# Keys and queries of the first attention: one evacuation by ScalarE, the split on GpSimd, and maxima one step later

## Chip, cores and metric

The kernel runs on the 8 cores of one Trainium2 chip. Each core computes a quarter of the tokens of one batch element's output; the cores don't talk to each other. The metric is the device time of the slowest core, in microseconds.

## What is computed

A macaron of two layers on x of shape (2, 2048, 128). The change touches only the attention of layer 0, the second line of the sum:

```python
x = L0_attn_x
x = x + 0.5 * _L0_ffn_ref(_layernorm(x), ...)
x = x + _L0_attn_ref(_layernorm(x), L0_attn_w_qkv, L0_attn_b_qkv, L0_attn_w_o, L0_attn_b_o)
x = x + 0.5 * _L0_ffn_ref(_layernorm(x), ...)
x = x + 0.5 * _L1_ffn_ref(...)      # 16 experts, two of them per token
x = x + _L1_attn_ref(...)
x = x + 0.5 * _L1_ffn_ref(...)

def _L0_attn_ref(x, w_qkv, b_qkv, w_o, b_o):    # S = 4, H = 16 heads of d = 8
    qkv = _skiparse_1d_single(x @ w_qkv + b_qkv, S)   # token n goes to sequence n % 4: 512 tokens each
    q, k, v = heads(split(qkv))
    probs = softmax(einsum('bhqd,bhkd->bhqk', q, k) / sqrt(d))
    return reverse(einsum('bhqk,bhkd->bhqd', probs, v)) @ w_o + b_o
```

## The kernel before

Operands of the large products are held as pairs of float16, a high part and a low part, and a product is three matmuls (high by high, high by low, low by high; the helper split3, lines 313 to 315). The attention's own scheme for keys and queries is different: a head has 8 channels and a set of 32 partitions, in which the projection writes the channels three times (the weights are laid out three times, the fourth copy is zero). On one of the copies the key is to be the high part, on the others the low part, and so on, so that one matmul over 32 partitions gives the exact product of the split operands. PART holds, for each partition, a 0 or 1 that says whether the high part is wanted there. LO0 is the biased projection times that 0 or 1, rounded to float16; the operand is the biased projection less LO0, again in float16. Heads come in groups of four (4 x 32 partitions), and a group of heads on one of the four sequences is a unit: 16 units, U0.

One loop over steps n sets the order of the whole first layer on each engine (layer0_pe, layer0_act, layer0_dve, layer0_pool). A step issues one slice of the feed-forward part: the gate and up projections of step n (WG, WU), and the down projection (WD) of step n - 4. Between these stand the pieces of the attention; a = n - ATT_AT is the attention's own step, UT = 8 steps make a unit, and `unit_at(a, ahead)` gives the unit and its position for a piece that runs so many steps ahead. ATT_AT = 67, so the scores run in steps 67 to 194. In the order of TensorE's queue a step is:

1. the gate projection (L313 to L315, WG), into bank G;
2. att0_pairs_pe: the scores S of two heads (L1433, waiting for the exponentials of the step before), then the transposed scores for the row maxima of a later unit, again two heads (L1439, waiting for the maximum of the step before), then, in four steps of eight, the weighted sum of V (L1451);
3. the up projection (WU);
4. att0_first_pe: the key projection of the unit 2 ahead (at position k=1), transposes, norms;
5. the down projection (WD);
6. att0_second_pe: the query projection (at the same position, q=1) and the V projection (v=2).

Both pairs use the heads that `pair_heads(t)` names, (2, 3) for an odd position and (0, 1) for an even one; head j sits on partitions 32j to 32j+31. The scores go by their position t, the maxima by their own position pos = (a + MLEAD0) % 8. The four results go to four different banks.

ScalarE does SG (tanh of the gate, L633), the exponentials P (L1527), HH (the high part of H, L642) and evacuations; VectorE does the maxima MX (L1570), MT (L1577, the maxima of a unit scaled and laid out for a transpose, at position m_nm=3 one unit ahead), SG times gate (L698), H (L712) and the rest; GpSimd does HL (L669), the low part of H, for the down projection of three steps later, and the rstd of the norms.

One PSUM bank, C_BANK, serves all the small pieces of the attention and the norms by turns. `claim_c(pe, freed, value)` makes TensorE wait, before it writes the bank, for the semaphore that the previous user named. For the key projection that semaphore is klo (KA0 written, by VectorE from the bank), for the query projection qlo (QA written, the same).

Of the kernel before, what the change touches and what calls it, by code (L numbers as in the profile page):

```python
# [29 lines left out]
P = 128  # L30
BATCH, SEQ, C = 2, 2048, 128
STRIDE = 4
GT = SEQ // STRIDE
# [19 lines left out]
HPU = 4  # L53
# [6 lines left out]
def program(nc, d):  # L60
    ctx = ExitStack()
    with ctx:
# [41 lines left out]
        NB = sb("NB", [P, 1])  # L104
        ID32 = sb("ID32", [P, P])
        ID16 = sb("ID16", [P, P], F16)
        BQL = sb("BQL", [P, H0 // HPU])
        BKL = sb("BKL", [P, H0 // HPU])
        MASK4 = sb("MASK4", [P, HPU, 4])
        PART = sb("PART", [P, 4])  # L110
        SEL = sb("SEL", [P, PAIRS, 2, I1], F16)
# [75 lines left out]
        MT = sb("MT", [P, TG, P], F16, only0)  # L187
        KA0 = sb("KA0", [P, 4, GT], F16, only0)
        LO0 = sb("LO0", [P, 2, GT], F16, only0)
        V0 = sb("V0", [P, 4, TG, HPU, 32], F32, only0)  # L190
        only0.close()
        P1 = sb("P1", [P, 4, GT], F32, only1)
# [170 lines left out]


        PIECES_AT, BEFORE_ATT = 30, 51
        DERIVED = 6

        def constants_dve(v, n):

            if n == 1:  # L370
                for k in (WQ0[0], WQ0[1], WK0[0], WK0[1]):
                    nc.vector.memset(k[:, :, :, 3, :], 0.0).then_inc(c["pad"], 1)
                nc.vector.memset(BQ0[:, :], 0.0).then_inc(c["pad"], 1)
                nc.vector.memset(BK0[:, :], MSC).then_inc(c["pad"], 1)
                nc.vector.memset(BDR[:, :], 0.0).then_inc(c["pad"], 1)
                nc.vector.memset(BD[1][:, :], 0.0).then_inc(c["pad"], 1)
            if n == 3:
                nc.vector.memset(SEL[:, :, :, :], 0.0).then_inc(c["pad"], 1)
                nc.vector.memset(MASK4[:, :, :], 1.0).then_inc(c["pad"], 1)
                nc.vector.memset(MT1[:, :, :], 0.0)  # L380
                nc.vector.memset(S16[:, :, :], 0.0).then_inc(c["s16"], 1)
            if n == PIECES_AT:
                v.wait_ge(ld_w, 16 * N_LDW)
                v.wait_ge(ld_c, 16 * N_LDC)
                v.wait_ge(c["pool"], 4)
                nc.vector.tensor_scalar(BU1[:, :], BU[:, :], 1.0, None, ALU.add).then_inc(c["derived"], 1)
                nc.vector.tensor_scalar(BGA[:, :], BG[:, :], ALPHA, None, ALU.mult).then_inc(c["derived"], 1)
                nc.vector.tensor_scalar(BDR[:, :], BDR[:, :], ALPHA, None, ALU.mult).then_inc(c["derived"], 1)
                nc.vector.reduce_sum(PART[:, :], MASK4[:, :, :].rearrange("p j r -> p r j"), AX.X)\
                    .then_inc(c["derived"], 1)  # L390
                v.wait_ge(c["derived"], DERIVED - 2)
                nc.vector.tensor_scalar(BQL[:, :], BQ0[:, :], PART[:, 2:3], None, ALU.mult).then_inc(c["derived"], 1)
                nc.vector.tensor_scalar(BKL[:, :], BK0[:, :], PART[:, 1:2], None, ALU.mult).then_inc(c["derived"], 1)
            if n == PIECES_AT + len(pieces) - 1:
                v.wait_ge(c["derived"], DERIVED)
            if 0 <= n - PIECES_AT < len(pieces):
                hi, _, raw = pieces[n - PIECES_AT]
                nc.vector.tensor_copy(hi, raw).then_inc(c["whi"], 1)
            if n == BEFORE_ATT:

                v.wait_ge(c["wlo"], len(pieces))
                v.wait_ge(c["derived"], DERIVED)
                nc.vector.memset(V0[:, :, :, :, :], 0.0).then_inc(c["vzero"], 1)
                v.wait_ge(c["vzero"], 1)
                nc.vector.memset(V0[:, :, :, :, D0:D0 + 1], 1.0)
                nc.vector.memset(MT[:, :, :], 0.0).then_inc(c["one"], 1)
                v.wait_ge(c["one"], 1)
# [33 lines left out]

        U0 = NG * (H0 // HPU)
        UT = 8
        MLEAD0, VLAG0, PRING = 13, 5, 6
        A0 = dict(k=1, q=1, otr=2, v=2, m_nm=3, mt=4)
        C0 = dict(turn=3, project=4, bias=5, stats=5, apply=7, tr=11)

# [206 lines left out]
        def layer0_pool(pool, s, sa):  # L654
            norm_rstd(pool, 0, 0)
            expert_lo(pool, nc.gpsimd, 0, 2)
            for n in range(N_STEPS):
                b = ffn_closing(n, "stats")
                if b is not None:
                    norm_rstd(pool, *ffn_next(b))  # L660
                g = early_norm(n, "stats")
                if g is not None:
                    norm_rstd(pool, 0, g)
                m = n - 1
                if 0 <= m < FFN_N:
                    pool.wait_ge(s["hi"], m + 1)
                    if m >= 4:
                        pool.wait_ge(s["down"], m - 3)
                    nc.gpsimd.tensor_tensor(HL[:, m % 4, :], H32[:, m % 4, :], HH[:, m % 4, :],  # L669
                                            ALU.subtract).then_inc(s["h"], 1)  # L670
                constants_pool(pool, n)
                for e, a in expert_piece(n, 1):
                    if a == 2:
                        expert_lo(pool, nc.gpsimd, e, a)
                g = att0_closing(n - ATT_AT, "stats")
                if g is not None:
                    norm_rstd(pool, 2, g)
                if n in moe_at:
                    for r, half in moe_at[n]:
                        moe_pool(pool, moe_s, r, half, FIRST)  # L680

                if n == MOE_N + 2:
                    normed(pool, 2, NG - 1)
                    nc.gpsimd.memset(V1[:, :, 2 * D1:2 * D1 + 1], 1.0).then_inc(c["one"], 1)
# [732 lines left out]
        def att0_pairs_pe(pe, s, a):  # L1417
# [2 lines left out]
            mu, pos = unit_at(a, MLEAD0)  # L1420
            if mu is not None:
                if pos == 0:
                    pe.wait_ge(s["qlo"], mu + 1)
                if mu or pos:
                    pe.wait_ge(s["mx"], mu * UT + pos)
# [29 lines left out]
        def att0_first_pe(pe, s, a):  # L1455

            u, t = unit_at(a, 2 * UT)
            if u is not None and t == A0["k"]:
                if u == 0:

                    pe.wait_ge(c["wlo"], len(pieces))
                    pe.wait_ge(c["one"], 1)
                    pe.wait_ge(c["idn"], 2)
                claim_c(pe, s["klo"], u + 1)
                split3(PS[:, C_BANK, :], [w[:, u % HEADGROUPS, :, :, :].rearrange("p j r d -> p (j r d)") for w in WK0],
                       xt(1, u // HEADGROUPS)).then_inc(s["kp"], 1)
            u, t = unit_at(a, -UT)
# [26 lines left out]
        def att0_second_pe(pe, s, a):  # L1494

            u, t = unit_at(a, 2 * UT)
            if u is not None and t == A0["q"]:
                claim_c(pe, s["qlo"], u + 1)
                split3(PS[:, C_BANK, :], [w[:, u % HEADGROUPS, :, :, :].rearrange("p j r d -> p (j r d)") for w in WQ0],
                       xt(1, u // HEADGROUPS)).then_inc(s["qp"], 1)  # L1500
            if u is not None and t == A0["v"]:
# [34 lines left out]
        def att0_first_act(act, s, a):  # L1536

            u, t = unit_at(a, 2 * UT)
            if u is not None and t == A0["k"]:
                act.wait_ge(s["kp"], u + 1)  # L1540
                hg = u % HEADGROUPS
                nc.scalar.activation(LO0[:, 0, :], PS[:, C_BANK, :], ACT.Identity, bias=BKL[:, hg:hg + 1],
                                     scale=PART[:, 1:2]).then_inc(s["khi"], 1)
            g = att0_closing(a, "turn")
            if g is not None:
                act.wait_ge(s["aot"], g + 1)
# [7 lines left out]
        def att0_second_act(act, s, a):  # L1554

            u, t = unit_at(a, 2 * UT)
            if u is not None and t == A0["q"]:
                act.wait_ge(s["qp"], u + 1)
                hg = u % HEADGROUPS
                nc.scalar.activation(LO0[:, 1, :], PS[:, C_BANK, :], ACT.Identity, bias=BQL[:, hg:hg + 1],  # L1560
                                     scale=PART[:, 2:3]).then_inc(s["qhi"], 1)

        def att0_pairs_dve(v, s, a):

# [15 lines left out]

        def att0_first_dve(v, s, a):

            u, t = unit_at(a, 2 * UT)
            if u is not None and t == A0["k"]:
                v.wait_ge(s["khi"], u + 1)
                hg = u % HEADGROUPS
                nc.vector.scalar_tensor_tensor(
                    out=KA0[:, u % 4, :], in0=PS[:, C_BANK, :], scalar=BK0[:, hg:hg + 1],
                    in1=LO0[:, 0, :], op0=ALU.add, op1=ALU.subtract).then_inc(s["klo"], 1)
            u, t = unit_at(a, -UT)  # L1590
            if u is not None and t == A0["otr"]:
                hg = u % HEADGROUPS
# [24 lines left out]
        def att0_second_dve(v, s, a):  # L1617

            u, t = unit_at(a, 2 * UT)
            if u is not None and t == A0["q"]:  # L1620
                v.wait_ge(s["qhi"], u + 1)
                hg = u % HEADGROUPS
                nc.vector.scalar_tensor_tensor(
                    out=QA[:, u % 4, :], in0=PS[:, C_BANK, :], scalar=BQ0[:, hg:hg + 1],
                    in1=LO0[:, 1, :], op0=ALU.add, op1=ALU.subtract).then_inc(s["qlo"], 1)
            if u is not None and t == A0["v"]:
                v.wait_ge(s["vp"], u + 1)
                if u >= 4:
# [23 lines left out]
            if g is not None:  # L1652
# [4 lines left out]
        moe_s = sems("moe", "gate up uc silu gb b prod hi h down yt ft x lg lgs t8 dl i8 ifl th w12 sa sc "  # L1657
                            "s16h s16 st s2")
        kv_s = sems("kv", "kp khi kfree vp vhi vfree")
        att_s = [sems("att0", "kp khi klo qp qhi qlo vp vf sm mx nm mt mrow st p32 av oev otr rc post aot aohi aolo "  # L1660
                      "wo x"),
                 sems("att1", "qp qhi qlo sm mx mr nm mt mrow st p32 pha phv plp plv av oev rc post aot aohi aolo wo "
                      "xb ostat oagg ovar orstd on")]
# [132 lines left out]
```

## Time and profile before

| | us |
|---|---|
| median of 3 runs | 1154.09 |
| the runs | 1153.41, 1154.09, 1176.08 |
| the profiled execution's own time | 1153.35 |
| its span, first to last instruction, slowest core (core 3) | 1151.6 |
| spans of the 8 cores | 1146.7 to 1151.6 |
| TensorE busy | 981.9 (85%) |
| VectorE busy | 873.9 (76%) |
| ScalarE busy | 658.4 (57%) |
| GpSimd busy | 556.4 (48%) |

A row of the time line gives the start and the duration in us, the engine (PE is TensorE, DVE VectorE, ACT ScalarE, POOL GpSimd), the line of the kernel, the operation, the tiles out<-in, the shapes and the count of instructions merged in the row. In brackets stands how long the engine had been idle before it and who ended that. A matmul is drawn with a modelled end: matmuls overlap in the array, and their starts say more than their durations.

### The profile page before, as it was taken

What the parts mean: (1) busy time and instruction counts of PE and PEld (TensorE: products, weight loads), DVE (VectorE), ACT (ScalarE), POOL (GpSimd) and SP (SyncE); (2) the same over time, 40 slices, a digit from 0 to 9 for tenths busy, and PEclk for the clock granted to TensorE, in tenths of its full rate; (3) what the DMA queues carried; (4) which work ended last, traced back from release to release, by engine and by line L of the source; (5) the groups of instructions that cost most, each with busy time, mean ns of one, the idle gap of its engine ahead of it and who ended that gap; (6) DMA issues with size and microseconds to landing.
All of it is one profiled execution on the core that took longest, in us unless ns stands there. A gap on an engine that the chain in (4) does not pass through costs nothing. (4 is left out here: it accounts for less than half of the span.)

```text
span 1151.6 us, 17439 instructions; the slowest of 8 cores (1146.7 to 1151.6 us)
## 1 busy us (share of the span) xinstructions
PE 981.9 (85%) x6022; PEld 420.0 (36%) x6022; DVE 873.9 (76%) x1561; ACT 658.4 (57%) x1102; POOL 556.4 (48%) x608
## 2 busy tenths in 40 slices
PE   5898998899889988899899999989776578889846
PEld 1443333333333332333233444434332144555522
DVE  5879688777887778777975565666689779899746
ACT  4664546566666665666567655545443167767823
POOL 3778643333333324333334474758454156666833
PEclk9999999999999999999999999999988689999967
DMA  9300000000000000000000000000000000000000
GB/s 247 94 11 1 1 1 1 1 1 1 1 1 1 1 1 1 1 1 1 1 1 1 1 1 1 1 1 1 1 1 1 0 1 2 1 1 1 2 0 10
DMA packets 16072, 11.44 MB, mean 10 GB/s; under 512 B 4176, under 2 KB 13296, under 8 KB 15984
## 3 DMA queue, kind: packets, MB, share of 16 engines
q1 hardware_dynamic: 15984, 10.33, 3.4%
q8 instruction: 48, 0.79, 0.3%
q14 instruction: 40, 0.33, 0.1%
HBM read 10.06 MB, written 0.26 MB: 9 GB/s over the span
## 5 line engine op out<-in xcount | busy, mean ns | idle before, releaser
L669 POOL TENSOR_TENSOR HL<-H,HH 128x512 f16<-128x512 f32 x256 | 298.0, 1168 | 373.9 <-ACT HH L642 373.8
L1570 DVE TENSOR_REDUCE MX<-PS 128x2 f32<-128x1024 f32 x128 | 156.5, 1222 | 61.1 <-PE PS L1439 60.4
L642 ACT CAST HH<-H 128x512 f16<-128x512 f32 x256 | 158.7, 620 | 17.6 <-DVE H L708 17.4
L633 ACT ACTIVATE SG<-PS 128x512 f32<-128x512 f32 x127 | 75.9, 597 | 152.2 <-PE PS L315 151.8
L708 DVE SCALAR_TENSOR_TENSOR H<-SG,PS 128x512 f32<-128x512 f32 x129 | 87.7, 682 | 79.3 <-PE PS L315 46.8
L1317 POOL TENSOR_TENSOR PL<-P,PH 128x512 f16<-128x512 f32 x96 | 116.8, 1235 | 58.5 <-ACT PH L1295 55.0
L630 ACT ACTIVATE SG<-PS 128x512 f32<-128x512 f32 x129 | 77.1, 598 | 115.9 <-PE PS L315 115.5
L1527 ACT ACTIVATE P<-PS 128x1024 f32<-128x1024 f32 x128 | 130.7, 1021 | 0.0
L313 PE MATMUL PS<-XTH,WG 128*128 128x512 f16 x256 | 98.7, 386 | 18.7 <-DVE SG L698 13.7
L313 PE MATMUL PS<-XTH,WU 128*128 128x512 f16 x256 | 99.0, 387 | 3.7 <-DVE H L708 3.5
L313 PE MATMUL PS<-HH,WD 128*128 128x512 f16 x256 | 97.4, 380 | 5.6 <-POOL HL L669 5.5
L1290 ACT ACTIVATE P<-PS 128x512 f32<-128x512 f32 x128 | 77.0, 604 | 40.7 <-PE PS L1228 38.6
L314 PE MATMUL PS<-XTL,WG 128*128 128x512 f16 x256 | 98.0, 383 | 0.0
L315 PE MATMUL PS<-XTH,WG 128*128 128x512 f16 x256 | 98.0, 383 | 0.0
L315 PE MATMUL PS<-XTH,WU 128*128 128x512 f16 x256 | 97.9, 382 | 0.0
L314 PE MATMUL PS<-XTL,WU 128*128 128x512 f16 x256 | 97.8, 382 | 0.0
L314 PE MATMUL PS<-HL,WD 128*128 128x512 f16 x256 | 97.3, 380 | 0.0
L315 PE MATMUL PS<-HH,WD 128*128 128x512 f16 x256 | 97.3, 380 | 0.0
L698 DVE SCALAR_TENSOR_TENSOR SG<-SG,PS 128x512 f32<-128x512 f32 x127 | 86.2, 679 | 13.1 <-ACT SG L633 13.1
L712 DVE TENSOR_TENSOR H<-SG,PS 128x512 f32<-128x512 f32 x127 | 86.8, 684 | 9.1 <-PE PS L315 5.7
L1165 DVE TENSOR_REDUCE MX<-PS 128x1 f32<-128x512 f32 x128 | 84.6, 681 | 3.9 <-PE PS L1157 3.3
L1157 PE MATMUL PS<-KA,Q 128*128 128x512 f16 x128 | 51.6, 410 | 30.1 <-DVE MX L1165 26.9
(255 smaller groups left out, 2017.7 us busy)
## 6 DMA issues: line engine op xcount, KB each, us to landing
WST<-in_L_ffn_Wg SPq DMA_DIRECT2D x8, 256.0 KB, 5.4
WST<-in_L_ffn_Wu SPq DMA_DIRECT2D x8, 256.0 KB, 5.7
WST<-in_L_ffn_Wd SPq DMA_DIRECT2D x8, 256.0 KB, 6.9
X<-in_L_attn_x SPq DMA_DIRECT2D x4, 256.0 KB, 7.0
RMD<-in_L_ffn_down_proj SPq DMA_DIRECT2D x1, 512.0 KB, 9.0
RWQ<-in_L_attn_Wq SPq DMA_DIRECT2D x1, 256.0 KB, 3.9
RWO<-in_L_attn_Wo SPq DMA_DIRECT2D x1, 256.0 KB, 4.5
out<-X SPq DMA_DIRECT2D x1, 256.0 KB, 2.3
```

The costliest lines, as they stand in the source:

```text
L313: nc.tensor.matmul(out, w[0], x[0], start=start, stop=False, **kw)
L314: nc.tensor.matmul(out, w[0], x[1], start=False, stop=False, **kw)
L315: return nc.tensor.matmul(out, w[1], x[0], start=False, stop=stop, **kw)
L642: nc.scalar.copy(HH[:, m % 4, :], H32[:, m % 4, :]).then_inc(s["hi"], 1)
L669: nc.gpsimd.tensor_tensor(HL[:, m % 4, :], H32[:, m % 4, :], HH[:, m % 4, :], ALU.subtract).then_inc(s["h"], 1)
L698: nc.vector.scalar_tensor_tensor(out=SG[:, n % 2, :], in0=SG[:, n % 2, :], scalar=1.0, in1=PS[:, ffn_bank(n, 0), :], op0=ALU.add, op1=ALU. ...
L708: nc.vector.scalar_tensor_tensor(out=H32[:, n % 4, :], in0=SG[:, n % 2, :], scalar=2.0, in1=PS[:, ffn_bank(n, 1), :], op0=ALU.mult, op1=AL ...
L712: nc.vector.tensor_tensor(H32[:, n % 4, :], SG[:, n % 2, :], PS[:, ffn_bank(n, 1), :], ALU.mult).then_inc(s["prod"], 1)
L1165: nc.vector.reduce_max(MX1[:, u % 4, i * NG + kc:i * NG + kc + 1], PS[:, M_BANK + t % 2, :], AX.X)\
L1317: nc.gpsimd.tensor_tensor(PL[:, st % RP, :], P1[:, st % 4, :], PH[:, st % RP, :], ALU.subtract).then_inc(s["plp"], 1)
L1527: nc.scalar.activation(P32[:, slot:slot + 2, :], PS[:, S0_BANK:S0_BANK + 2, :], ACT.Exp, scale=float(D0) ** -0.5).then_inc(s["p32"], 1)
L1570: nc.vector.reduce_max(MX[:, mu % 2, first:first + TG + 1:TG], PS[:, M0_BANK:M0_BANK + 2, :], AX.X)\
```

## The change

Keys and queries leave bank C in one ScalarE ACTIVATE each, with the bias added, as float32 into a new tile KQ32 (semaphores kev, qev). The bank is free from then on. GpSimd makes LO0 and the difference from KQ32 in SBUF; VectorE no longer takes part. BQL and BKL, the biases premultiplied by PART, go. The maxima begin 12 steps ahead of the scores of their unit instead of 13, and their first matmul waits for klo and qlo of the unit. On GpSimd the two instructions for the keys stand behind HL in the step of the key projection, those for the queries ahead of HL in the step after.

```diff
+        KQ32 = sb("KQ32", [P, 2, GT], F32, only0)
...
-        DERIVED = 6
+        DERIVED = 4
...
-                v.wait_ge(c["derived"], DERIVED - 2)
-                nc.vector.tensor_scalar(BQL[:, :], BQ0[:, :], PART[:, 2:3], None, ALU.mult).then_inc(c["derived"], 1)
-                nc.vector.tensor_scalar(BKL[:, :], BK0[:, :], PART[:, 1:2], None, ALU.mult).then_inc(c["derived"], 1)
...
-        MLEAD0, VLAG0, PRING = 13, 5, 6
+        MLEAD0, VLAG0, PRING = 12, 5, 6
...
+                att0_queries_pool(pool, sa, n - ATT_AT)
                 m = n - 1
                 if 0 <= m < FFN_N:
                     pool.wait_ge(s["hi"], m + 1)
...
                     nc.gpsimd.tensor_tensor(HL[:, m % 4, :], H32[:, m % 4, :], HH[:, m % 4, :],
                                             ALU.subtract).then_inc(s["h"], 1)
+                att0_keys_pool(pool, sa, n - ATT_AT)
...
                 if pos == 0:
+                    pe.wait_ge(s["klo"], mu + 1)
                     pe.wait_ge(s["qlo"], mu + 1)
...
-                claim_c(pe, s["klo"], u + 1)
+                claim_c(pe, s["kev"], u + 1)
...
-                claim_c(pe, s["qlo"], u + 1)
+                claim_c(pe, s["qev"], u + 1)
...
                 act.wait_ge(s["kp"], u + 1)
+                if u:
+                    act.wait_ge(s["klo"], u)
                 hg = u % HEADGROUPS
-                nc.scalar.activation(LO0[:, 0, :], PS[:, C_BANK, :], ACT.Identity, bias=BKL[:, hg:hg + 1],
-                                     scale=PART[:, 1:2]).then_inc(s["khi"], 1)
+                nc.scalar.activation(KQ32[:, 0, :], PS[:, C_BANK, :], ACT.Identity, bias=BK0[:, hg:hg + 1],
+                                     scale=1.0).then_inc(s["kev"], 1)
...
+        def att0_keys_pool(pool, s, a):
+
+            u, t = unit_at(a, 2 * UT)
+            if u is not None and t == A0["k"]:
+                pool.wait_ge(s["kev"], u + 1)
+                nc.gpsimd.tensor_scalar(LO0[:, 0, :], KQ32[:, 0, :], PART[:, 1:2], None, ALU.mult)\
+                    .then_inc(s["khi"], 1)
+                pool.wait_ge(s["khi"], u + 1)
+                if u >= 4:
+                    pool.wait_ge(s["st"], (u - 3) * UT)
+                nc.gpsimd.tensor_tensor(KA0[:, u % 4, :], KQ32[:, 0, :], LO0[:, 0, :], ALU.subtract)\
+                    .then_inc(s["klo"], 1)
...
-            u, t = unit_at(a, 2 * UT)
-            if u is not None and t == A0["k"]:
-                v.wait_ge(s["khi"], u + 1)
-                hg = u % HEADGROUPS
-                nc.vector.scalar_tensor_tensor(
-                    out=KA0[:, u % 4, :], in0=PS[:, C_BANK, :], scalar=BK0[:, hg:hg + 1],
-                    in1=LO0[:, 0, :], op0=ALU.add, op1=ALU.subtract).then_inc(s["klo"], 1)
```

The queries are treated as the keys are: KQ32[:, 1] by ScalarE at position q, and att0_queries_pool at position A0["q"] + 1 with PART[:, 2:3] and QA; VectorE's instruction for QA goes.

## Rows read from the trace of the kernel before

**Rows 1.** The waits of all engines: who waited for whom, us in total, times, longest.
```profile
PE PS L313 <- DVE SG L698: 13.7, 24, 1.2
...
PE PS L313 <- DVE KA L1587: 10.6, 15, 1.3
PE PS L1472 <- DVE QA L1623: 10.1, 13, 0.8
```

**Rows 2.** The time line, a step with the weighted sum of V (t=7).
```profile
287.40 0.39 PE L1433 MATMUL PS<-QA,KA 32*128 32x512 f16 x2
287.41 0.39 PE L1439 MATMUL PS<-KA,QA 32*128 32x512 f16 x2
287.73 1.07 PE L1451 MATMUL PS<-P,V 128*32 128x512 f32 x8
287.87 1.23 DVE L1570 TENSOR_REDUCE MX<-PS 128x2 f32<-128x1024 f32 x1 [0.83 <-PE PS L1439]
...
289.60 1.16 POOL L669 TENSOR_TENSOR HL<-H,HH 128x512 f16<-128x512 f32 x1 [2.22 <-ACT HH L642]
...
290.77 0.39 PE L1433 MATMUL PS<-QA,KA 32*128 32x512 f16 x2
```

**Rows 3.** The time line, step 54: maxima, no scores yet.
```profile
140.57 0.39 PE L1439 MATMUL PS<-KA,QA 32*128 32x512 f16 x2
...
140.89 0.39 PE L313 MATMUL PS<-XTH,WU 128*128 128x512 f16 x1
...
142.63 0.38 PE L315 MATMUL PS<-XTH,WG 128*128 128x512 f16 x1
142.94 0.39 PE L1439 MATMUL PS<-KA,QA 32*128 32x512 f16 x2
```

**Rows 4.** The time line, the steps t=1 and t=2 of one unit.
```profile
294.15 0.39 PE L1439 MATMUL PS<-KA,QA 32*128 32x512 f16 x2
...
295.65 0.79 ACT L1542 ACTIVATE LO<-PS,BKL,PART 128x512 f16<-128x512 f32 x1
...
296.21 0.38 PE L315 MATMUL PS<-HH,WD 128*128 128x512 f16 x1
...
296.47 0.75 DVE L1587 SCALAR_TENSOR_TENSOR KA<-PS,BK,LO 128x512 f16<-128x512 f32 x1
...
297.27 0.39 PE L313 MATMUL PS<-XTH,WQ 128*128 128x512 f16 x1 [0.69 <-DVE KA L1587]
...
298.68 0.39 PE L1439 MATMUL PS<-KA,QA 32*128 32x512 f16 x2
...
299.62 1.22 DVE L1570 TENSOR_REDUCE MX<-PS 128x2 f32<-128x1024 f32 x1
...
301.34 0.25 DVE L1596 RECIPROCAL RC<-PS 128x16 f32<-128x16 f32 x1
...
301.63 0.29 DVE L1600 TENSOR_TENSOR AO<-PS,RC 128x128 f32<-128x128 f32 x1
...
303.03 0.39 PE L1433 MATMUL PS<-QA,KA 32*128 32x512 f16 x2
```

**Rows 5.** The time line, a step t=3 with MT.
```profile
274.30 0.39 PE L1433 MATMUL PS<-QA,KA 32*128 32x512 f16 x2
...
275.91 0.19 DVE L1577 TENSOR_SCALAR MT<-MX 128x16 f16<-128x16 f32 x1
...
276.72 0.39 PE L313 MATMUL PS<-XTH,WG 128*128 128x512 f16 x1 [0.63 <-DVE SG L698]
...
277.48 0.39 PE L1433 MATMUL PS<-QA,KA 32*128 32x512 f16 x2
```

**Rows 6.** The time line, an MT that met an HL.
```profile
162.95 1.15 POOL L669 TENSOR_TENSOR HL<-H,HH 128x512 f16<-128x512 f32 x1 [1.49 <-ACT HH L642]
163.24 0.93 DVE L1577 TENSOR_SCALAR MT<-MX 128x16 f16<-128x16 f32 x1
```

**Rows 7.** Groups by line and form: GpSimd with one input; busy us, mean ns, idle.
```profile
L262 POOL TENSOR_SCALAR VEf<-MVf 128x4 f32<-128x4 f32 x12 | 2.8, 233 | 0.1
```

More of the change, by code:

```diff
@@ L106, in program @@
         ID16 = sb("ID16", [P, P], F16)
-        BQL = sb("BQL", [P, H0 // HPU])
-        BKL = sb("BKL", [P, H0 // HPU])
         MASK4 = sb("MASK4", [P, HPU, 4])
@@ L1558, in att0_second_act, with att0_queries_pool @@
                 act.wait_ge(s["qp"], u + 1)
+                if u:
+                    act.wait_ge(s["qlo"], u)
                 hg = u % HEADGROUPS
-                nc.scalar.activation(LO0[:, 1, :], PS[:, C_BANK, :], ACT.Identity, bias=BQL[:, hg:hg + 1],
-                                     scale=PART[:, 2:3]).then_inc(s["qhi"], 1)
+                nc.scalar.activation(KQ32[:, 1, :], PS[:, C_BANK, :], ACT.Identity, bias=BQ0[:, hg:hg + 1],
+                                     scale=1.0).then_inc(s["qev"], 1)
+        def att0_keys_pool(pool, s, a):
[9 more added lines that the diff above has]
+                    .then_inc(s["klo"], 1)
+        def att0_queries_pool(pool, s, a):
+            u, t = unit_at(a, 2 * UT)
+            if u is not None and t == A0["q"] + 1:
+                pool.wait_ge(s["qev"], u + 1)
+                nc.gpsimd.tensor_scalar(LO0[:, 1, :], KQ32[:, 1, :], PART[:, 2:3], None, ALU.mult)\
+                    .then_inc(s["qhi"], 1)
+                pool.wait_ge(s["qhi"], u + 1)
+                if u >= 4:
+                    pool.wait_ge(s["st"], (u - 3) * UT)
+                nc.gpsimd.tensor_tensor(QA[:, u % 4, :], KQ32[:, 1, :], LO0[:, 1, :], ALU.subtract)\
+                    .then_inc(s["qlo"], 1)
         def att0_pairs_dve(v, s, a):
@@ L1619, in att0_second_dve @@
             u, t = unit_at(a, 2 * UT)
[L1620 to L1625, printed above, removed]
             if u is not None and t == A0["v"]:
@@ L1659, in program @@
         kv_s = sems("kv", "kp khi kfree vp vhi vfree")
-        att_s = [sems("att0", "kp khi klo qp qhi qlo vp vf sm mx nm mt mrow st p32 av oev otr rc post aot aohi aolo "
+        att_s = [sems("att0", "kp kev khi klo qp qev qhi qlo vp vf sm mx nm mt mrow st p32 av oev otr rc post aot aohi aolo "
                       "wo x"),
```

## The prediction

> **What bounds the kernel now.** I read the waits first, then the time line of the first attention (roughly 140 to 641 us), step by step. A step is one pass of the outer loop, and on the time line it runs from one start of a score matmul (L1433 or L1439) to the next; eight steps make a unit. I number steps by t, the position of the scores: t=1 is the step that projects keys and queries.
>
> In four steps of each unit (t=5, 6, 7, 0) the weighted sum of V runs, and there TensorE waits for nobody. The reader is to see that the step lasts 3.37 us and that maxima and SG are done long before the next pair of score matmuls [rows 2]. These steps are bound by TensorE: whatever is added to its queue lengthens them one for one.
>
> In t=1 and t=2 TensorE does wait. Bank C goes from the key projection to the query projection to the transpose of OS, and each handover goes by ScalarE and then VectorE. The waits put 10.6 us in 15 stalls on KA and 10.1 us in 13 stalls on QA [rows 1]. The stretch shows one of them: the last down matmul before the query projection starts at 296.21, its successor could have started some 0.22 later, at 296.43, and starts at 297.27 when KA is written, so 0.84 us is lost [rows 4]. In the next step the maxima start 0.94 us after the pair (299.62 against 298.68), because QA stands ahead of them on VectorE [rows 4], and the transpose waits 10.1 / 13 = 0.78 us [rows 1]. A further 13.7 us in 24 stalls is TensorE waiting for SG, steps that VectorE paces [rows 1]; t=3 is one such step, 3.18 us long [rows 5].
>
> **What the change takes away.** Two VectorE instructions of 0.75 us (KA, QA) go from t=1, and the claim on the bank is released by ScalarE. The key evacuation starts at 295.65 and takes 0.79; it ends at 296.44, or 2.29 us after the pair at 294.15 [rows 4]. TensorE comes to the query projection 2.28 us after the pair now, and 2.49 after the change (next part). A hop from engine to engine costs about 0.07. So this wait goes entirely: minus 0.84 us at t=1. I keep 0.79 for the new ACTIVATE, which has one operand per partition fewer and float32 output; it would have to grow by more than 0.1 to show.
>
> At t=2 the maxima start right behind their matmuls. In a step with no wait ahead they start 0.47 after the pair [rows 2], here 0.94 [rows 4]. The chain from there, maxima, SG, RC, AO, V projection, next pair, is unbroken and VectorE's throughout [rows 4], so it moves as a whole. The transpose is no longer late: the query evacuation will end before TensorE has finished its pair. What is late next is AO.
>
> **What the lead of 12 adds, and no instruction shows.** The scores of a step use heads (0,1) or (2,3) by the parity of t, and so do the maxima by the parity of their position. With a lead of 13 the parities are opposite: the four matmuls sit on four different sets of 32 partitions. They start within 0.01 us of each other, and the next work follows 0.33 us after them [rows 2]. In the steps before the scores begin only the two matmuls of the maxima run, and the next work follows after 0.32 us [rows 3]. The second pair is therefore free today, and only because its rows are free. With a lead of 12 both pairs want the same 32 rows, 0 and 1 or 2 and 3, and the second must stream behind the first.
>
> Its price appears nowhere in the trace. From below: nothing, if rows didn't matter. From above: the full 0.39 us of one such matmul [rows 2], if the second starts only when the first has ended. I take 0.21: nine 512-column matmuls on the full array follow each other in a step, and their first and last starts, 140.89 and 142.63, are eight spacings apart, 0.22 each [rows 3], though each is drawn with 0.38. The second pair has 512 columns too, so it should cost one such spacing or a hair less. The Trainium skill (TensorEngine Tiling (Array Packing), Key Properties) says that tiles work independently and are tied to partitions, which gives the same overlap today and its loss after. Its section Instruction Overhead has some 60 cycles for each matmul; by that the price is 572 cycles, 0.24 us, and the sum below would be 3 us higher, an estimate from that page alone. No run here shows it yet.
>
> The maxima also move by one step. The last of a unit now falls into t=3, straight ahead of MT, which needs it. Today MT starts at 275.91 [rows 5], which is 0.09 before the maximum ahead of it ends (274.30 + 0.47 + 1.23 = 276.00, with the offset and the duration of [rows 2]). A wait on VectorE's own result costs a start behind the end: RC ends at 301.59 and AO starts at 301.63 [rows 4]. So MT, and SG behind it, are 0.13 later, and t=3 is a step in which TensorE waits for SG, 0.63 us [rows 5].
>
> **What GpSimd takes on.** Four instructions a unit. The two subtractions have the form of HL, 1.16 us [rows 2]. The two multiplications have one input; the nearest rows are 0.23 us for 128x4 [rows 7] and the two-input 1.16 for the size [rows 2]. I take 0.8, nearer the upper end since the size is that one's. That makes 0.8 + 1.16 + 0.1 for the wait, twice: 4.1 us. HL ends 2.20 + 1.16 = 3.4 us after the pair in a V step [rows 2], some 4.0 at t=1, where ScalarE has the keys to evacuate first; then keys until 6.1, queries until 8.1, then HL of t=2 until 9.3. The first maxima matmul that needs them is in t=4, at 3.90 + 4.09 + 3.52 = 11.5 us. That leaves 3.4 us. HL itself is due on TensorE three steps after it is made, some 10 us, so a delay of 3 us is covered. Behind the waiting GpSimd instructions only HL and, at t=4 to t=7, the rstd of the norms are queued; by then the backlog is gone. Cost taken: nothing. The semaphores ahead of the ACTIVATEs (klo, qlo of the unit before) are eight steps old. BQL, BKL: nothing.
>
> **The sum.** t=1: 4.53 - 0.84 + 0.21 = 3.90. t=2: 4.35 - (0.94 - 0.47) + 0.21 = 4.09. t=3: 3.18 + 0.21 + 0.13 = 3.52 [rows 4, 5]. t=4: + 0.21. Steps with V: + 0.21 each, unless something else paces them.
>
> Thirteen units lie between the ramps (t=1 from 206 to 570 us). t=1: 13 x -0.63 = -8.2. t=2: 13 x -0.26 = -3.4. t=3: 13 x 0.34 = +4.4. t=4: 13 x 0.21 = +2.7. Of 56 steps with V, I count 17 in which a norm or a closing makes VectorE or bank C the bound (the stalls on SG show them, [rows 1]); 39 x 0.21 = +8.2. The ramps: three more key steps lose 0.5 to 0.8 each, -1.8; step 54 loses its maxima, -0.4; one step at the end gains them with MT, +1.1; five more steps carry both pairs, +1.0. About nothing together. Sum: +3.7 us. The profiled execution took 1153.35 us around its span of 1151.6; the median of the runs is 0.7 above it. 1154.1 + 3.7 = 1157.8, say 1158: the gain on the bank is paid back in TensorE's rows.
>
> **The rivals.**
> (a) Rows don't collide, or the pairs interleave. The same sum with a price of 0: some 97 steps carry the price (52 + 39 + about 6), so 97 x 0.21 = 20 us less: 1137. For it: no row shows a collision. Against it: the two-pair step is as short as the one-pair step, which needs real overlap in separate rows [rows 2, 3].
> (b) The second pair waits for the end of the first, 0.39 instead of 0.21: 97 x 0.18 = +17: 1175. The mechanism passes plus 2% from a price of about 0.41, which a drain between the pairs would make; that is the case on the slower side. For it: going from 128-row work to a pair and back already costs 0.32 where the streaming is 0.21 [rows 3]. Against it: matmuls on the full array follow each other at 0.22 though each is drawn with 0.38 [rows 3].
> (c) MT is held by GpSimd. At 163.24 an MT that normally takes 0.19 took 0.93, and it ended just when an HL that began at 162.95 did [rows 6]. In t=3 HL starts 2.20 after the pair [rows 2] and MT would start at 1.95; 0.25 us more delay, or a backlog of GpSimd that ends after 1.95, and MT is held for up to 1.1 us in some 8 to 13 units: +8 to +14: 1168. The Trainium skill (GPSIMD Engine Reference, Key points) says that GpSimd shares its SBUF interfaces with VectorE; the row above agrees.
> (d) GpSimd is late for the first maxima in t=4. It decides from 4.1 + 3.4 = 7.5 us for the four instructions, 1.9 each, above the 1.16 of HL [rows 2]. Each further microsecond would be one of TensorE: with 2.5 each, 2.4 x 15 = 36 us, 1194.
>
> **How the numbers follow.** Forecast 0.60; (a) 0.07; (b) 0.15, a third of it beyond 2%; (c) 0.14; (d) 0.04. A range of 1147 to 1175 holds the forecast with its bounds (a price of 0.10 to 0.30), (c) and most of (b), and leaves out (a) and (d). Faster by over 2% (below 1131) 0.02; slower by over 2% (above 1177) 0.09; within 2%, about what this kernel's measurement can tell from no change, 0.89.
>
> **What would show it.** Right: the 0.69 and 0.78 stalls on KA and QA are gone and no stall on the new evacuations takes their place; t=1 lasts 3.9; in steps with V the matmuls of the maxima start 0.21 after the scores and the step lasts 3.58; t=3 lasts 3.5. Wrong: V steps still 3.37 (a), 3.75 (b); MT at about 1 us (c); L1439 waiting for GpSimd at t=4 (d). The sum is also wrong if t=2 shortens further than the chain through AO lets it.

## The result

The changed kernel is slower by 1.0%: ratio to the kernel before 1.010, 95% interval 1.006 to 1.015. The profiled executions are 1166.62 us against 1153.35, so +13.3, where +3.7 was forecast. The medians (1201.57 of four executions against 1165.09) hold some in which a die ran at a lower clock, on both sides; the ratio and all that follows leave these out.

| | before | after |
|---|---|---|
| profiled execution | 1153.35 | 1166.62 |
| its span | 1151.6 | 1164.9 |
| executions undisturbed | 1153.41, 1154.09 | 1164.99, 1166.62 |
| last pair of scores starts at | 641.11 | 652.07 |
| TensorE busy | 981.9 | 1003.8 |
| VectorE busy | 873.9 | 862.8 |
| GpSimd busy | 556.4 | 641.9 |

Of the 13.3 us, 11.0 have come by the last pair of scores: the loss is in the first attention (the steps before 67 gained 0.9, those from 67 on lost 11.8). Laying the steps of both kernels side by side, position by position, gives where. Each row is a sum over the steps 67 to 193 of the length after less the length before.

| position | a plain step, before -> after | forecast | sum, us |
|---|---|---|---|
| t=1 | 4.53 -> 3.88 | 3.90 | -9.2 |
| t=2 | 4.35 -> 4.07 | 4.09 | -3.8 |
| t=3 | 3.18 -> 4.09 | 3.52 | +13.9 |
| t=4 | 3.18 -> 3.35 | 3.39 | +2.4 |
| t=5, 6, 7, 0 | 3.37 -> 3.58 | 3.58 | +8.5 |

Seven of the eight positions came to a few hundredths of what was forecast; t=3 did not. (Columns of the waits, as in [rows 1]: who waited for whom, us in total, times, longest.) In the kernel after, TensorE's waits of the first attention are these; below them stands the wait on AO of the kernel before.

```profile
PE PS L312 <- DVE SG L696: 20.4, 28, 1.4
...
PE PS L312 <- DVE AO L1622: 6.9, 13, 0.5
...
PE PS L312 <- ACT KQ L1543: 0.2, 1, 0.2
```
```profile
PE PS L313 <- DVE AO L1600: 2.7, 13, 0.2
```

The two waits on KA and QA of [rows 1] are gone, and the evacuation that took their place costs 0.2 us, once. The wait on SG has grown from 13.7 to 20.4, and the one on AO, the next user of the bank, from 2.7 to 6.9.

A step with V in the kernel after, to be held against [rows 2]:

```profile
289.33 0.39 PE L1432 MATMUL PS<-QA,KA 32*128 32x512 f16 x2
...
289.56 0.38 PE L1438 MATMUL PS<-KA,QA 32*128 32x512 f16 x2
289.87 1.07 PE L1450 MATMUL PS<-P,V 128*32 128x512 f32 x8
...
289.98 1.23 DVE L1599 TENSOR_REDUCE MX<-PS 128x2 f32<-128x1024 f32 x1 [1.04 <-PE PS L1438]
...
292.91 0.39 PE L1432 MATMUL PS<-QA,KA 32*128 32x512 f16 x2
```

The maxima's matmuls no longer start with the scores (0.01 behind) but 0.23 behind them; the next work follows 0.54 after the pair instead of 0.33; the step is 3.58 long. Nothing in the kernel names this cost: four matmuls of the same shape, in the same order, to the same banks.

The key step and the one after it, against [rows 4]. The last down matmul is followed by the query projection with no gap:

```profile
266.77 0.39 PE L1432 MATMUL PS<-QA,KA 32*128 32x512 f16 x2
...
268.28 0.69 ACT L1543 ACTIVATE KQ<-PS,BK 128x512 f32<-128x512 f32 x1
...
269.26 0.38 PE L312 MATMUL PS<-XTH,WQ 128*128 128x512 f16 x1
...
270.65 0.39 PE L1432 MATMUL PS<-QA,KA 32*128 32x512 f16 x2
...
273.32 0.29 DVE L1622 TENSOR_TENSOR AO<-PS,RC 128x128 f32<-128x128 f32 x1
...
273.67 0.19 PE L312 MATMUL PS<-WV,XTH 128*128 128x32 f16 x1 [0.53 <-DVE AO L1622]
...
274.73 0.39 PE L1432 MATMUL PS<-QA,KA 32*128 32x512 f16 x2
```

And the step that failed, t=3 of the same unit, all of GpSimd's queue from the key step on and VectorE's MT:

```profile
269.56 1.16 POOL L666 TENSOR_TENSOR HL<-H,HH 128x512 f16<-128x512 f32 x1 [2.36 <-ACT HH L638]
270.69 1.57 POOL L1571 TENSOR_SCALAR LO<-KQ,PART 128x512 f16<-128x512 f32 x1
272.34 1.16 POOL L1576 TENSOR_TENSOR KA<-KQ,LO 128x512 f16<-128x512 f32 x1
273.47 1.56 POOL L1584 TENSOR_SCALAR LO<-KQ,PART 128x512 f16<-128x512 f32 x1
275.12 1.16 POOL L1589 TENSOR_TENSOR QA<-KQ,LO 128x512 f16<-128x512 f32 x1
276.23 1.15 POOL L666 TENSOR_TENSOR HL<-H,HH 128x512 f16<-128x512 f32 x1
```
```profile
275.37 1.23 DVE L1599 TENSOR_REDUCE MX<-PS 128x2 f32<-128x1024 f32 x1 [0.91 <-PE PS L1438]
...
276.63 0.81 DVE L1606 TENSOR_SCALAR MT<-MX 128x16 f16<-128x16 f32 x1
277.33 0.68 DVE L696 SCALAR_TENSOR_TENSOR SG<-SG,PS 128x512 f32<-128x512 f32 x1
```

GpSimd has no pause over 0.1 us between 269.56 and 277.38. The multiplication takes 1.57 us, not the 0.8 of the forecast, so the HL of t=2 begins at 276.23 instead of some 1.5 us sooner, and MT starts 0.40 after it, at 276.63. MT lasts 0.81 instead of 0.19 [rows 5] and is through at 277.44, 0.06 after HL's end. SG stands behind it, and TensorE waits for SG.

### The profile page after: what moved, and what is told of

The parts are those of the page before. It is cut to its first block and busy times, and to the rows that moved or that the text cites. A ratio compares the mean times of both kernels' runs of the same rounds, so it can differ in the third digit from the quotient of the medians.

```text
span 1164.9 us, 17539 instructions; the slowest of 8 cores (1158.8 to 1164.9 us)
## 1 busy us (share of the span) xinstructions
PE 1003.8 (86%) x6022; PEld 424.1 (36%) x6022; DVE 862.8 (74%) x1527; ACT 656.7 (56%) x1102; POOL 641.9 (55%) x672
## 5 line engine op out<-in xcount | busy, mean ns | idle before, releaser
L312 PE MATMUL PS<-XTH,WG 128*128 128x512 f16 x256 | 98.3, 384 | 24.9 <-DVE SG L696 20.4
```

Source lines behind the costliest of these rows:

```text
L312: nc.tensor.matmul(out, w[0], x[0], start=start, stop=False, **kw)
```

## The experiments

Ten kernels; ratios are to the kernel before, run on the same chip, with 95% intervals. "The changed kernel" is at 1.010.

**Maxima on the other heads.** Part one of the account: the shared rows.

```diff
-                for b, j in enumerate(pair_heads(pos)):
+                for b, j in enumerate(pair_heads(pos + 1)):
...
-                i, j = pos // 2, pair_heads(pos)[0]
+                i, j = pos // 2, pair_heads(pos + 1)[0]
```

> The changed kernel, with one thing different: the maxima take the heads of the other parity (pair_heads(pos + 1)), so at a lead of 12 the two pairs of score matmuls sit on four different sets of 32 partitions again. Theory: sharing the rows costs 0.21 us in some 97 steps. Steps with V go from 3.58 back to 3.37, the matmuls of the maxima start within 0.01 of the scores, and the kernel is 20 us faster than the changed one: 1145, or 8 us below the kernel before (ratio to before 0.993). MT starts 0.21 earlier, still into HL. Rival: what lengthens the steps with V is GpSimd's extra load or the new waits, not the rows; then they stay at 3.58 and the ratio at 1.010.

Measured: 1139.7 us, ratio 0.988 (0.9865 to 0.990). Steps with V are back at 3.37 and the maxima's matmuls start with the scores. The rival is out: GpSimd's load and the new waits are all still there. By the ratios it gained some 25.5 us rather than 20, and the rest is again t=3, which went from 4.09 to 3.35 although only 0.21 was to be had there from the rows. GpSimd's queue, then VectorE's, in that step:

```profile
269.17 1.15 POOL L1589 TENSOR_TENSOR QA<-KQ,LO 128x512 f16<-128x512 f32 x1
270.28 1.16 POOL L666 TENSOR_TENSOR HL<-H,HH 128x512 f16<-128x512 f32 x1
```
```profile
270.13 0.24 DVE L1606 TENSOR_SCALAR MT<-MX 128x16 f16<-128x16 f32 x1
```

MT starts at 270.13, in the last 0.2 us of GpSimd's subtraction and ahead of HL, and gets through at the seam. The 0.21 us by which it came sooner decided whether it was held for 0.6. The expectation had said "still into HL"; that was wrong.

**MT behind H.** Part two: is t=3 long because of MT?

```diff
         def att0_pairs_dve(v, s, a):
...
-            u, t = unit_at(a, UT)
-            if u is not None and t == A0["m_nm"]:
-                v.wait_ge(s["mx"], (u + 1) * UT)
...
-                nc.vector.tensor_scalar(MT[:, :, 3 * D0:P:32].rearrange("p i j -> p j i"),
...
         def att0_second_dve(v, s, a):
+            u, t = unit_at(a, UT)
+            if u is not None and t == A0["m_nm"]:
+                v.wait_ge(s["mx"], (u + 1) * UT)
...
+                nc.vector.tensor_scalar(MT[:, :, 3 * D0:P:32].rearrange("p i j -> p j i"),
...
```

> The changed kernel, with MT issued behind H (L710) in its step instead of straight behind the last maximum. Theory: t=3 lasts 4.09 instead of 3.52 because MT (0.81 instead of 0.19) is held by a GpSimd instruction and SG, for which TensorE waits, stands behind it. Behind H it delays nobody, held or not: t=3 lasts 3.18 + 0.21 = 3.4, so 14 x 0.7 = 10 us less than the changed kernel, ratio to before 1.001. Rival: t=3 is long because of something ahead of SG other than MT (the late maximum itself, ScalarE); then it stays near 4.1 and the ratio at 1.010.

Measured: 1153.91 us, ratio 1.0004 (0.9993 to 1.0016). t=3 is 3.28. VectorE's queue there, with the HL that GpSimd runs beside it:

```profile
274.53 0.68 DVE L696 SCALAR_TENSOR_TENSOR SG<-SG,PS 128x512 f32<-128x512 f32 x1
275.24 0.69 DVE L710 TENSOR_TENSOR H<-SG,PS 128x512 f32<-128x512 f32 x1
275.36 1.16 POOL L666 TENSOR_TENSOR HL<-H,HH 128x512 f16<-128x512 f32 x1
275.84 0.73 DVE L1638 TENSOR_SCALAR MT<-MX 128x16 f16<-128x16 f32 x1
```

MT is held here too (0.73, until HL ends), but behind SG and H it costs next to nothing: only the first t=4 is longer, by 0.3. Its place in the queue, not its length, was the loss.

**Both edits.**

> Both edits together: maxima on the other heads, MT behind H. If the two costs are separate they add: 20 + 10 us less than the changed kernel, t=1 3.7, t=2 3.9, t=3 3.2, V steps 3.37: 1135, ratio to before 0.984. If one hides the other (a step that loses one delay is then bound by the other), it stays at 0.99.

Measured: 1136.58 us, ratio 0.986 (0.984 to 0.987); t=1 3.67, t=2 3.90, t=3 3.10, V steps 3.37. The two gains (25.5 and 11.3) add to 28.6 only, for two reasons. The first edit had already taken MT out of HL's way, so that MT behind H takes just 4.7 us more from the steps t=3. And it puts 2.5 back into the steps t=4: in three units t=4 lasts 4.71 instead of 4.18, and in one 3.92 instead of 3.10. There MT, held until HL ends, delays X and the maximum that stand behind it, and the matmuls that take MT (L1489) wait for up to 1.1 us.

**The kernel before with the lead of 12 alone.** It has the shared rows and MT right behind its last maximum, and none of GpSimd's new work.

```diff
-        MLEAD0, VLAG0, PRING = 13, 5, 6
+        MLEAD0, VLAG0, PRING = 12, 5, 6
```

> The kernel before, with the lead of 12 alone; VectorE still makes KA and QA. Theory: steps with V go to 3.58; t=1 and t=2 take up part of the 0.21 in their waits for KA and QA (together +0.2, not +0.4); MT waits for its own last maximum (+0.13) but starts before HL does and is not held, so t=3 is 3.5 and MT lasts 0.19. Sum some +18 us: 1171, ratio 1.016. Rival: MT is long in the changed kernel because of its wait for the last maximum, not because of GpSimd; then MT is 0.8 here too, t=3 is 4.1, and the ratio is 1.023.

Measured: 1170.85 us, ratio 1.015 (1.013 to 1.017). V steps 3.58, t=1 4.59, t=2 4.35, t=3 3.48. MT in t=3, with HL behind it:

```profile
276.52 1.23 DVE L1570 TENSOR_REDUCE MX<-PS 128x2 f32<-128x1024 f32 x1 [0.70 <-PE PS L1439]
...
277.78 0.20 DVE L1577 TENSOR_SCALAR MT<-MX 128x16 f16<-128x16 f32 x1
278.07 1.16 POOL L669 TENSOR_TENSOR HL<-H,HH 128x512 f16<-128x512 f32 x1 [3.17 <-ACT HH L642]
```

MT has the same wait for its own last maximum and lasts 0.20, so that wait doesn't make it long. It also starts only 0.29 before HL. And t=1 and t=2 show how a bound that stands elsewhere takes up a delay: the pair is 0.21 longer there too, but the steps grew by 0.06 and 0.00.

**The kernel before with the lead of 12 and the maxima on the other heads.**

> The kernel before with the lead of 12 and the maxima on the other heads, so on free rows. Theory: the whole cost of the lead of 12 is the shared rows, but for MT's wait for its own last maximum: t=3 is 3.18 + 0.07 to 0.13, everything else as before: 1154 to 1156, ratio 1.001. Rival: the later maxima cost something of their own (the ramp, the other unit at each position); then the ratio is 1.005 or more.

Measured: ratio 1.002 (1.001 to 1.0035). On core 2 t=3 is 3.31 (+0.13) and every other position is as before. So of the 1.5% of the lead of 12, 1.3% are the rows; MT's wait is the small rest. This kernel differs from the first one of this section (0.988) only by where keys and queries are split: taking that off the bank and VectorE is worth 1.4%, which the shared rows and MT had hidden.

**The changed kernel with the lead of 13.** Did it have to be 12?

> The changed kernel with the old lead of 13: the split on GpSimd stays, the rows are free again, MT no longer follows the last maximum of its unit. Theory: in the kernel with the maxima on the other heads the queries are written 9.5 us after the pair of t=1, and the pair of t=3 comes after 7.6. With a lead of 13 that pair waits for them: t=3 is 1.7 to 1.9 us longer (5.0), with a stall on GpSimd's QA, 15 times: 25 us on top of 1139.7, so 1165, ratio 1.010. Rival: GpSimd's four instructions are not late, as with 0.8 us for the multiplication; then 1138 to 1140, ratio 0.988.

Measured: 1180.44 us, ratio 1.023 (1.021 to 1.025), 15 us more than expected. The direction was right and the size wrong. GpSimd's queue in t=2 and the pair of t=3:

```profile
284.08 1.56 POOL L1584 TENSOR_SCALAR LO<-KQ,PART 128x512 f16<-128x512 f32 x1
285.72 1.15 POOL L1589 TENSOR_TENSOR QA<-KQ,LO 128x512 f16<-128x512 f32 x1
...
286.97 0.55 PE L1432 MATMUL PS<-QA,KA 32*128 32x512 f16 x2 [1.96 <-issue]
286.98 0.55 PE L1438 MATMUL PS<-KA,QA 32*128 32x512 f16 x2
```

TensorE waits 1.96 us for QA (the view calls it issue: it names no engine, but the pair starts 0.10 after QA is written). Fourteen pairs wait so, 28 us together. Two more waits, of 3.35 and 2.86 us, fall before the scores begin; the expectation had left that part out, and the first pair of scores comes 9.0 us later than with the maxima on the other heads. And behind most of these waits the matmuls are drawn with 0.55 or more instead of 0.39. The granted clock of this kernel shows why (columns: window, its length, busy us and count of PE, PEld, DVE, ACT, POOL, then PEclk, DMA share, GB/s; the second line is the changed kernel with the lead of 12):

```profile
200.00:610.00 410.00, 359.81 (x2191) 131.17 (x2190) 303.18 (x494) 240.43 (x364) 200.76 (x177) 0.96 0.00 1
```
```profile
200.00:610.00 410.00, 373.63 (x2237) 129.81 (x2230) 315.60 (x487) 244.93 (x372) 201.56 (x176) 1.00 0.00 1
```

It was 0.96 over this stretch against 1.00, and 0.87 against 1.00 in the stretch 138 to 165. Behind 11 of the 14 waits of nearly 2 us or more, TensorE worked for a while at the lower of its two clocks (1.2 instead of 2.4 GHz). What that cost can be read from t=3, which has the same work and the same lead in the kernel before: behind the three waits with no drop of the clock t=3 lasts 3.18, exactly as there, behind the others 3.8 to 4.5 in the units where it was 3.18. In sum that is 9.7 us.

**The queries in one GpSimd instruction.**

```diff
-                nc.gpsimd.tensor_scalar(LO0[:, 1, :], KQ32[:, 1, :], PART[:, 2:3], None, ALU.mult)\
-                    .then_inc(s["qhi"], 1)
-                pool.wait_ge(s["qhi"], u + 1)
...
-                nc.gpsimd.tensor_tensor(QA[:, u % 4, :], KQ32[:, 1, :], LO0[:, 1, :], ALU.subtract)\
+                nc.gpsimd.tensor_tensor(QA[:, u % 4, :], KQ32[:, 1, :], KQ32[:, 1, :], ALU.mult)\
```

> The changed kernel, but GpSimd makes the queries in one TENSOR_TENSOR instead of a multiplication by PART and a subtraction (the queries are then not split: that part of the computation is left out). Theory: without the 1.57 us of the multiplication the HL of t=2 ends before MT starts, MT lasts 0.2, t=3 goes from 4.09 to the 3.48 of the kernel before with a lead of 12, 14 x 0.6 = 8 us less than the changed kernel: ratio 1.003. Rival: MT is held by whatever GpSimd runs, since it is never idle there; then MT stays at 0.8 and the ratio at 1.010.

This kernel leaves the split of the queries out (QA is the float32 projection times itself), so only its time means something. Measured: 1154.86 us, ratio 1.0004 (0.9993 to 1.0016), three tenths of a percent better than expected. t=3 is 3.48, to the hundredth that of the kernel before with the lead of 12. GpSimd and MT in t=3:

```profile
269.07 1.15 POOL L666 TENSOR_TENSOR HL<-H,HH 128x512 f16<-128x512 f32 x1
...
271.26 0.20 DVE L1603 TENSOR_SCALAR MT<-MX 128x16 f16<-128x16 f32 x1
271.55 1.16 POOL L666 TENSOR_TENSOR HL<-H,HH 128x512 f16<-128x512 f32 x1 [1.33 <-ACT HH L638]
```

With 1.57 us of multiplication fewer (the one instruction that is left takes 1.04), MT falls into a pause of GpSimd. With this the chain is closed from both ends: the same MT in the same place lasts 0.20 when GpSimd pauses and 0.81 when it runs.

**SG ahead of the maximum, MT behind H, maxima on the other heads.** From here on the question is what the kernel could be.

```diff
-                att0_pairs_dve(v, sa, n - ATT_AT)
                 if n < FFN_N:
                     if not by_silu(n):
...
                             .then_inc(s["silu"], 1)
+                att0_pairs_dve(v, sa, n - ATT_AT)
```

> Both edits (maxima on the other heads, MT behind H), and VectorE does SG ahead of the maximum in each step. Theory: in t=3 and t=4 TensorE waits for SG, which stands behind 1.23 us of maximum; ahead of it SG is done at +1.45 and the next pair then waits for the maximum instead, some 2.7 to 2.8 after the pair: -0.3 to -0.4 in each of t=3 and t=4, perhaps in t=2, nothing in steps with V: 8 to 10 us below both edits, 1127, ratio 0.978. Rival: the maximum takes SG's place as the bound to the full; then it stays at 0.985.

Measured: ratio 0.9845 (0.982 to 0.987), no different from both edits. t=3 fell to 2.82 as expected, but t=4 rose to 3.47 and t=2 to 4.16. TensorE and MT in t=4:

```profile
271.88 0.39 PE L1432 MATMUL PS<-QA,KA 32*128 32x512 f16 x2 [0.37 <-DVE MX L1599]
...
272.13 0.88 DVE L1638 TENSOR_SCALAR MT<-MX 128x16 f16<-128x16 f32 x1
...
273.07 0.40 PE L1489 MATMUL PS<-ID,MT 128*128 128x128 f16 x4 [0.80 <-DVE MT L1638]
```

MT behind H had been free as long as t=3 was long. With t=3 short it is what t=4 waits for, and it is held for 0.88.

**The same with MT back behind the maximum.**

> Maxima on the other heads, SG ahead of the maximum on VectorE, MT back straight behind the maximum (ahead of H). With MT behind H and SG first, t=4 lasted 3.47 with 0.80 of it waiting for MT. Theory: with MT ahead of H that wait goes, t=4 is 2.9, held or not; t=1 to t=4 are 3.67 + 4.16 + 2.81 + 2.9 = 13.5 against 13.8 with both edits and 14.1 with SG first and MT behind H: 1136.6 - 4 = 1132, ratio 0.981. Rival: MT is held by GpSimd here and TensorE waits for it all the same; then 1136, ratio 0.985.

Measured: 1133.36 us, ratio 0.982 (0.981 to 0.9835). t=4 is 2.70 in a plain unit. The rival wasn't put to the test in most units: MT starts there in the last 0.2 us of a GpSimd instruction and lasts 0.25.

**And the small pieces of bank C ahead of the maximum.**

```diff
-                att0_pairs_dve(v, sa, n - ATT_AT)
                 if n < FFN_N:
...
                             .then_inc(s["silu"], 1)
                 att0_first_dve(v, sa, n - ATT_AT)
+                att0_pairs_dve(v, sa, n - ATT_AT)
```

> As the last, and the small pieces of bank C (RC, AO, QA, norms: att0_first_dve) ahead of the maximum too. Theory: in t=2 TensorE waits 0.83 for AO, which stands behind 1.23 of maximum; ahead of it AO is done when the V projection wants the bank, and the step is bound by VectorE's 3.5 us of work in it instead of 4.16 or 3.90. t=3 2.9, t=4 3.2. 13 x 0.5 = 6 us less than with SG first alone: 1127, ratio 0.976. Rival: the maximum, now behind everything, makes the next pair wait (MX is what TensorE waits for in t=2, t=3 and t=4) and the time stays at 1132 to 1136.

Measured: 1125.7 us, ratio 0.975 (0.973 to 0.976). In a plain unit t=2 is 3.16, t=3 2.81, t=4 2.99. AO is now written at 262.68, before the V projection wants the bank at 262.88, and the maximum comes after it:

```profile
262.39 0.29 DVE L1622 TENSOR_TENSOR AO<-PS,RC 128x128 f32<-128x128 f32 x1
262.60 1.22 DVE L1599 TENSOR_REDUCE MX<-PS 128x2 f32<-128x1024 f32 x1
...
262.88 0.18 PE L312 MATMUL PS<-WV,XTH 128*128 128x32 f16 x1
```

This kernel has the whole change in it, with the maxima on the other heads and three calls on VectorE in another order. It beats the kernel before by 2.5% and the changed one by 3.5%. The kernel before was not run with the same order of calls, so how much of the 2.5% needs the change is not shown; what is shown is the 1.4% between the two kernels with the maxima on the other heads.

## Why the prediction was right or wrong

**The result lies in the range (the undisturbed executions are at 1165 and 1166.6, the range ends at 1175), with the sign of the forecast, but the change is more than three times the size.** Forecast +3.7, measured +12 to +13.

**The bank (right).** t=1 was forecast at 3.90 and is 3.88, t=2 at 4.09 and is 4.07. The stalls on KA and QA went, the evacuations put one of 0.2 us in their place, and AO was what came next. The ACTIVATE takes 0.69 where 0.79 was kept.

**The price of the rows (right, and shown).** 0.21 was taken for a cost that no row of the kernel before has; the V steps grew by 0.21. Giving the maxima the other heads takes it away in the changed kernel and in the kernel before with the lead of 12 alike. Rival (a), no collision, and rival (b), 0.39, are out. The Trainium skill's rule (TensorEngine Tiling (Array Packing), Key Properties: tiles are independent and tied to partitions) is what these runs show. The 60 cycles of its section Instruction Overhead make 0.24, an estimate; the trace has 0.23 between the starts and 0.21 in the steps.

**MT's wait for its own maximum (right).** 0.13 was forecast; the kernel before with the lead of 12 on free rows has 3.31 for 3.18.

**What GpSimd takes on (wrong; this is the step that failed).** The forecast took 0.8 us for the multiplication, between 0.23 for a tiny instruction with one input and 1.16 for a large one with two, and used 1.16 as its upper end. That a two-input instruction bounds a one-input one from above was an assumption, and no row bore it: the multiplication takes 1.57. Nor was the end of the backlog held against MT at that upper end. At 0.8 the HL of t=2 ends at 9.3, 1.3 after the pair of t=3 (3.90 + 4.09 = 7.99). At 1.16 it ends at 4.0 + 2 x 2.42 + 1.16 = 10.0, or 2.0 after it, with nothing left to the 1.95 at which MT comes. So "cost taken: nothing" had no margin even inside the forecast's own bounds. Two multiplications of 1.57 made the backlog 1.5 us longer, HL of t=2 ended at about 2.65 after the pair of t=3 instead of before MT's 1.95, and MT was held. "Cost taken: nothing" was right for everything that waits for GpSimd's results: the queries were written at 276.28, 9.5 us after the pair of t=1 at 266.77, and the pair that wants them starts 12.0 after it (forecast: 8.1 and 11.5). It was wrong for what waits for GpSimd to pause, and MT was held in 15 units of 16.

**Rival (c) is what happened, beside the forecast, and not in its place.** It had the mechanism, the row [rows 6], the condition (a backlog that ends after 1.95) and the price, +8 to +14; it had a chance of 0.14. From t=3 alone the steps 67 to 193 got 13.9 us where the forecast has 5.5 (4.4, and 1.1 for the step with MT at the end), 8 us more: nearly all by which the sum fell short. The Trainium skill (GPSIMD Engine Reference, Key points) has the two engines share SBUF interfaces, with contention for VectorE instructions in a 2-port mode or with two SBUF inputs. The trace agrees that they block each other for MT, which has one SBUF input; in which mode MT runs, no run here shows. The maximum and SG beside it, which read PSUM, kept their 1.23 and 0.68 while GpSimd ran. With the multiplication at the forecast's own upper end the sum stands at the edge of the condition; with a price left open up to 1.6 it would have crossed it, and (c) would have been the forecast, at 1166 to 1168.

**Rival (d), GpSimd late (out, but near).** At the lead of 12 there is no stall on the queries. At 13 there is one of 1.96 us in each unit. The lead of 12 was needed; only the heads should have gone with it.

**The rest.** From the first pair of scores to the last, all eight cores grew alike, from 467.0 to 467.2 us before to 478.9 to 479.1 after, by 11.9. What follows the last pair differs from core to core in either kernel: 508.5 to 510.6 before, 509.2 to 512.8 after. The +13.3 compares core 3 with core 5, and on core 3 alone this last part is 510.5 and 510.2. So the 2.3 us outside the +11.0 are within the spread of the cores. In the mean of the eight the last part is 1.0 longer, in stretches that the change doesn't touch; that stays open.

## What to carry to other kernels

In this kernel two pairs of matmuls that use 32 of the 128 rows each were free beside each other on different rows and cost 0.21 us on the same ones: when a lead or a lag between two such streams is changed, look at which rows each uses in the same step, since neither the count nor the order of instructions shows it. Before work goes to GpSimd, list the small VectorE instructions that run from SBUF to SBUF while it is busy (MT is the one that mattered here) and who waits behind them: MT was held until GpSimd's instruction ended, and a fraction of a microsecond of timing decided whether it happened. Where a term has no row, put its upper end into every condition of the rivals, not only into the sum. The cheapest repair for both was order (other heads, the critical small pieces ahead of the long reduction), worth three times what the change itself had lost.

## What the runs showed of the hardware

A GpSimd TENSOR_SCALAR with one input of 128x512 float32, a per-partition scalar and float16 output took 1.57 us in each of 32 cases; the TENSOR_TENSOR with two inputs of that size and the same output took 1.16. One input was not cheaper than two. (Times of GpSimd are rough, but the next instruction started 0.08 us after, so the queue bears it out.) A TENSOR_TENSOR with the same tile as both inputs took 1.04.

An ACTIVATE with a per-partition bias and a constant scale took 0.69 to 0.71 us; with a per-partition scale as well 0.78 to 0.80, on the same shape. The first writes float32 and the second float16, and no run tells the two differences apart.

MT, 128x16 from SBUF to SBUF, took 0.20 us with GpSimd idle, 0.24 when it began 0.19 us before GpSimd's instruction ended, and 0.73 to 0.93 in the rows shown when it began early in one (1.2 at most). Each time that it was held it ended 0.05 to 0.07 us after the GpSimd instruction in which it had begun.
